# Where the causal mask of the second attention's row maxima is added: on TensorE or in VectorE's own instruction

## The edit

The second attention's mask products on TensorE are gone. A constant tile `causal` of 128 x 384 in f32 (256 columns of zeros, then the 128 x 128 mask) takes the place of the bf16 mask, and VectorE replaces its reduction by one tensor_tensor_reduce, which adds the last `keys` columns of that tile to the bank, scales by -1, writes the sums back to the bank and leaves their minimum in neg_max. The first attention (k = 0) keeps its instructions, and so does the mask of the second score pass (`maskt`).

```diff
-        maskq = sb("maskq", [P, P], BF16)
+        causal = sb("causal", [P, T])
...
-                chain(dve.tensor_copy(maskq[:], setup_cst[:, _COLS["maskq"]]))
+                chain(dve.memset(causal[:, 0:T - P], 0.0))
+                chain(dve.tensor_copy(causal[:, T - P:T], setup_cst[:, _COLS["maskq"]]))
...
                             mm = pe.matmul(bank[:, 0:keys], heads_t[k][r:r + rows, b, tile[t]],
-                                           heads_t[k][r:r + rows, 6 + b, 0:keys], start=True, stop=(k == 0))
-                            if k == 0:
-                                mm.then_inc(v_full, 1)
-                        if k == 1:
-                            for bank in banks:
-                                pe.matmul(bank[:, tile[t]], identb[:], maskq[:], start=False, stop=True
-                                          ).then_inc(v_full, 1)
+                                           heads_t[k][r:r + rows, 6 + b, 0:keys], start=True, stop=True)
+                            mm.then_inc(v_full, 1)
...
-                            dve.tensor_reduce(neg_max[k][g % 2][:, t, at:at + 1], bank[:, 0:keys], AX.X,
-                                              ALU.max, negate=True).then_inc(v_free, 1)
+                            if k == 0:
+                                dve.tensor_reduce(neg_max[k][g % 2][:, t, at:at + 1], bank[:, 0:keys], AX.X,
+                                                  ALU.max, negate=True).then_inc(v_free, 1)
+                            else:
+                                dve.tensor_tensor_reduce(
+                                    bank[:, 0:keys], bank[:, 0:keys], causal[:, T - keys:T], -1.0, -NEG,
+                                    ALU.add, ALU.min, neg_max[k][g % 2][:, t, at:at + 1]).then_inc(v_free, 1)
```

## The program it belongs to

```python
T, D_MODEL, N_HEADS, HD = 384, 192, 6, 32
q = rope(proj(x, qA, qB)); k = rope(proj(x, kA, kB)); v = proj(x, vA, vB)
att = einsum('bhqd,bhkd->bhqk', q, k) / sqrt(HD)
att = where(tril(ones(T, T)), att, -inf)          # the causal mask
att = softmax(att, axis=-1)
out = einsum('bhqk,bhkd->bhqd', att, v)
h = h + out.transpose(0, 2, 1, 3).reshape(B, T, D_MODEL) @ o_w
```

## Where the time went without the edit

| | before |
|---|---|
| profiled execution, its own time | 4679.07 us |
| its span in the trace | 4677.3 us |
| mean granted TensorE clock | 0.942 of full speed |
| busy over the span: PE, DVE, ACT, POOL | 92%, 61%, 48%, 51% |
| PE, mask products of the maxima (L838) | 576 of 128 columns, 86.3 us busy, 233 ns each |
| PE, products of the second attention's maxima (L832, 96 partitions) | 576, 145.9 us busy |
| DVE, reductions of the maxima (L1104), both attentions | 1728, 777.2 us busy, 491 ns each |

### Its profile

How to read it: one execution, slowest core, us unless ns; L and a number is a source line. 1 busy time by engine, 2 the same in 40 slices (tenths; PEclk the granted TensorE clock), 3 DMA queues, 4 the chain that set the end, 5 groups by cost and what they waited for, 6 DMA issues and landing times. The chain is left out here.

```text
span 4677.3 us, 78002 instructions
## 1 busy us (share of the span) xinstructions
PE 4294.4 (92%) x26706; PEld 3317.1 (71%) x26706; DVE 2874.1 (61%) x8055; ACT 2253.2 (48%) x5154; POOL 2365.7 (51%) x2439
## 2 busy tenths in 40 slices
PE   2799999999999999899999999999988599999999
PEld 1566666666666666666666766666666499999998
DVE  4476777767776767576777677676755333333333
ACT  1455555555555555455555555555544233333333
POOL 2355555555555555454555555555544245555555
PEclk8799999999999999899999999999989699999999
DMA  9500000000000000000000000000000121222220
GB/s 162 88 11 11 12 9 12 9 12 11 10 10 11 13 11 14 8 16 9 14 9 12 9 12 11 10 10 10 13 6 14 52 50 46 68 69 53 66 54 20
DMA packets 159008, 122.16 MB, mean 26 GB/s; under 512 B 63808, under 2 KB 150359, under 8 KB 158615
## 3 DMA queue, kind: packets, MB, share of 16 engines
q1 hardware_dynamic: 123990, 80.19, 7.8%
q0 software_dynamic: 34624, 36.92, 3.0%
HBM read 76.75 MB, written 74.58 MB: 32 GB/s over the span
## 5 line engine op out<-in xcount | busy, mean ns | idle before, releaser
L760 ACT ACTIVATE probs<-bank_a 128x384 f32<-128x384 f32 (+2 forms) x1728 | 692.1, 453 | 659.2 <-PE bank_a L857 414.3
L1104 DVE TENSOR_REDUCE neg_max<-bank_v 128x1 f32<-128x352 f32 (+3 forms) x1728 | 777.2, 491 | 189.8 <-PE bank_v L832 98.6
L652 POOL TENSOR_SCALAR gate_tanh<-gate_tanh 128x384 f32<-128x384 f32 x320 | 381.0, 1191 | 671.4 <-ACT gate_tanh L777 668.6
L832 PE MATMUL bank_v<-heads_t 50*128 50x352 f32 (+4 forms) x1728 | 397.3, 397 | 81.4 <-DVE neg_max L1104 59.6
L875 PE MATMUL bank_o<-probs,v 128*32 128x384 f32 (+3 forms) x3456 | 446.0, 490 | 4.1 <-ACT probs L760 0.5
L857 PE MATMUL bank_a<-heads_t 50*128 50x384 f32 (+3 forms) x1728 | 390.8, 388 | 45.5 <-ACT probs L760 37.3
L832 PEld LDWEIGHTS bank_v<-heads_t 50*128 50x128 f32 (+1 forms) x1728 | 213.2, 192 | 301.5 <-DVE neg_max L1104 143.7
L1409 POOL DMA_INDIRECT out_tokens<-res,token x232 | 231.0, 996 | 380.6 <-DVE res L1595 328.7
L619 POOL TENSOR_TENSOR rstd<-ve,pow_half 128x3 f32<-128x3 f32 x128 | 113.8, 889 | 565.5 <-DVE ve L1043 563.6
L983 PE MATMUL bank_a<-ffn_x,w_ffn 128*128 128x384 f32 x1600 | 391.0, 377 | 0.0
L1474 PE MATMUL e_bank_a<-split_t,w_in 128*128 128x384 f32 (+1 forms) x1600 | 342.7, 345 | 31.8 <-DVE split_t L1543 31.8
(11 more groups left out here) (227 smaller groups left out, 9107.6 us busy)
## 6 DMA issues: line engine op xcount, KB each, us to landing
xs_dram<-zeros SPq DMA_DIRECT2D x29, 780.0 KB, 19.7
rows<-xs_dram SPq DMA_DIRECT2D x232, 96.0 KB
out_tokens<-h_z SPq DMA_DIRECT2D x32, 288.0 KB, 2.3
rows<-xs_dram SPq DMA_DIRECT2D x232, 33.5 KB
raw<-in_w SPq DMA_DIRECT2D x8, 512.0 KB
raw<-in_w SPq DMA_DIRECT2D x16, 256.0 KB
sofar<-out_tokens,token POOLq DMA_INDIRECT x232
out_tokens<-res,token POOLq DMA_INDIRECT x232
```

Source lines behind the costliest of these rows:

```text
L652: step(pool.tensor_scalar(gate_tanh[:, m, :], gate_tanh[:, m, :], 1.0, None, ALU.add))
L760: act.activation(probs[:, n % NPROBS, i, lo:T], empty("score", k, g, kt, i)[:, lo:T], ACT.Exp, scale=DHS[k] ** -0.5).then_inc(a_free, 1)
L832: mm = pe.matmul(bank[:, 0:keys], heads_t[k][r:r + rows, b, tile[t]], heads_t[k][r:r + rows, 6 + b, 0:keys], start=True, stop=(k == 0))
L1104: dve.tensor_reduce(neg_max[k][g % 2][:, t, at:at + 1], bank[:, 0:keys], AX.X, ALU.max, negate=True).then_inc(v_free, 1)
```

## On the chip

The kernel needs nearly the same time, 0.49% more.

The changed kernel takes 4701.57 us (median of 10 runs, 4692.4 to 4711.16) against 4679.08 us before (10 runs, 4669.05 to 4688.15). The ratio is 1.0049, with a 95% interval of 1.0035 to 1.0062: it is slower by half a per cent, 22.5 us.

The account below looks back on a forecast made before the run. The prediction took TensorE to bound the kernel where the change acts: 4679 - 38 (products removed) + 14 (later banks) = 4655 us, rounded down to 4653 us for VectorE's earlier start, 8 times in 10 between 4620 and 4698 us.

Parts of the forecast that it names:

- What bounds the kernel: Where the change acts, TensorE bounds: PE busy 667 of 700 us, VectorE second at 499 of 700 us.
- The products hold PE for 0.10 to 0.2 us a pair, 38 us in all: Second attention's maxima: removing 288 pairs of mask products frees PE 29 to 58 us, likeliest 38 us.
- All of it lies on PE's path: On TensorE, the whole time of the removed mask products, likeliest 38 us, comes off the kernel's time.
- VectorE, 60 to 130 ns more for each instruction, 35 to 75 us: On VectorE, each of 576 new instructions costs 60 to 130 ns more, 35 to 75 us within 3600 us.
- A quarter of it, 9 to 19 us, comes back through the banks: VectorE releases banks of maxima later, so PE waits longer: a quarter of VectorE's added time, 9 to 19 us.
- The way to the other side that was named: New VectorE instruction takes 250 ns more, 144 us, half reaching PE: 4713 us; chance of slower by over 0.5% 0.21.

## Review

### Why the prediction was wrong

The main cause of the measured outcome is the granted TensorE clock: its mean fell from 0.942 to 0.928, that is from 543 to 677 us at the low level of 1.2 GHz, when the 576 small mask products were removed. With the products left out and VectorE untouched the kernel took 4697.37 us (ratio 1.0029, 1.0019 to 1.0039) at a clock of 0.930, slower though it had less to do. With the products kept and the new VectorE instruction added, it took 4672.39 us (ratio 0.998) at 0.942.

- **What bounds the kernel: right, but incomplete.** TensorE bounds it, and VectorE has room. The rate of TensorE was taken as given: the window of 700 us that the prediction read shows a clock of 0.96, and nothing was made of it.
- **The products hold PE for 0.10 to 0.2 us a pair, 38 us in all: about right at a constant clock, as an estimate.** Time multiplied by the mean clock fell from 4404 to 4366 us, by 38 us (from 4406 to 4364 in the two profiled executions).
- **"All of it lies on PE's path" and so comes off the time: this is the step that failed.** The work came off, the clock did not stay: the prediction put a change of the clock at nothing, without a reason. Some 134 us more at half speed are about 67 us of lost work, against the 38 to 42 us that were saved; the difference is the 25 us by which the profiled span grew. This is one account and not a second proof, since the saving is itself read off the clock; what shows the cause is the runs with one half of the change each. The clock did not fall more often, it stayed low longer: between 150 and 3600 us, 71 stretches of 5.0 us before and 68 of 6.6 us after. Nor did all of the products lie on the path: PE's idle time rose from 382.9 to 394.1 us (394.7 with the products alone left out), since for instance transposes behind the first pair's maxima now wait for GpSimd 32 times, 9.7 us in all against 3.5. That wait is 9.7 us too with only the first pair's products left out, and 3.5 us with only the others left out. Filler products of the same size in the same units, which compute nothing, brought the clock back to a median of 0.940 and the time to 4692.29 us; in the feed-forward they brought it to 0.938, at 4706.15 us, so there the filler cost what the clock gave.
- **VectorE, 60 to 130 ns more for each instruction, 35 to 75 us: the mechanism was right, the size at the lower edge or below.** An accumulator read of 140 ns came with each, and 29 ns more of the pass over 384 columns; most of the read is hidden, so a pair over 128 columns is 0.12 us longer, 0.06 us each, and VectorE is busy 26.2 us more, 45 ns each.
- **A quarter of it, 9 to 19 us, comes back through the banks: not seen in the waits.** PE's waits for banks of maxima were 59.6 us before and 61.3 us after; with the products left out and VectorE untouched they were 62.2 us. With the products kept, the new instruction made nothing slower (0.998, 0.9965 to 0.9994). With the products gone, 4697.37 us at ratio 1.0029 stands beside 4701.57 us at 1.0049: 4 us by the times and 9 us by the ratios, whose intervals overlap. Worked out from those intervals, up to some 17 us could be VectorE's there, so a cost of the predicted size is not excluded in the kernel as changed.
- **The way to the other side that was named, 250 ns more for each instruction and 144 us more of VectorE: not what happened.** It was 45 to 60 ns. The kernel did end on the other side, but by a way that the prediction did not hold. The range ended at 4698 us, 3.6 us short.

What stays open is why the clock stays low longer, and which stretches decide. Through 10 us at the low level after the change PE shows as busy all of the time, and the clock did not rise. Leaving out only the 192 products of the first pair of heads lowered the clock to 0.931 (4700.87 us), leaving out only the other 384 lowered it to 0.935 (4689.51 us), and both together gave no more than the first. The same work is at the low level in one kernel and not in another. That the changes merely shift the work against the moments at which the clock can change is a rival that no run here excludes: no run holds that shift fixed. It would have to give a low clock in all four kernels with products missing (406 to 447 us at the low level between 150 and 3600 us) and a high one in all four with 576 products or fillers (345 to 362 us).

The Trainium skill, on its page "TensorE: Matmul & The Clock Gate", section "Part 1: The HAM clock gate", says that the ratio of the clock follows how busy TensorE has lately been. By that rule removing work can slow what is left, and the mean clocks agree: 0.942 with the products, 0.928 without.

### What to carry to other kernels

Before work is taken off TensorE, read its granted clock in the stretch: where it moves between its two levels while PE shows as busy, small products may be holding it up, and taking them away can cost more than they did. Multiply the time by the mean clock on both sides; if the result falls while the time rises, work was saved and the clock ate it (about: the parts do not add up exactly). Count too how long the clock stays low, not only how often it falls. Test a trade between two engines by its two halves apart, since one half may be free and the other the whole effect.

### What the hardware did that was not expected

- 576 bf16 products of 128 columns, some 0.10 us a pair where they cost anything, kept the mean clock 0.011 to 0.014 higher. As useless filler they brought 0.010 to 0.012 of it back.
- The clock stayed at its low level through 10 us in which PE was busy all of the time (2474 to 2484 us of the changed kernel).
- The clock differs between executions of the very same program, and the time mostly follows it: of 15 runs of the kernel before, the fastest took 4647.79 us at 0.948 and the slowest 4694.23 us at 0.937. That spread is larger than the effect of the change. One of the 51 runs departs from the rule, with 4687.56 us at 0.949.
- A fused add and reduction in VectorE is two instructions. This case's trace shows 576 passes and 576 accumulator reads of 140 ns, most of each hidden under the passes. The Trainium skill says the same of such an operation on its page "VectorE: DVE Perf Modes", section "Two Vector instructions with no wait between them": one that also writes out its accumulator is two instructions.
